# A two-sided transformer layer on one core: the attention context divided and rounded one chunk ahead in the output stage, and two items moved up in VectorE's order in the projection stage

## The edit

In the output stage, `divide` for a chunk goes from the early part of VectorE's step to the end of the step before (and ahead of the loop for the first chunk); ScalarE rounds the context at the start of its step, ahead of all eight gelu blocks, where it was behind the sixth; `context_low` goes into VectorE's first two rounds of the gelu loop. In the projection stage, VectorE takes the low halves of `x2nT` one gelu block earlier, and `bias_tile(j, 1)` goes ahead of the gate and the first residual tile. No operation is added, removed or resized.

```diff
 # project_phase, vector
-                for b in range(5):
+                for b in range(4):
                     if front:
                         dve_gelu_lo(dve, f, i, b)
...
                     for k in range(KD):
                         take_lo(dve, f, x2nT, k, j, x2_hi_s, x2_lo_s)
-                for b in range(5, FB):
+                for b in range(4, FB):
...
                     if ahead:
                         next_apply(i, t)
+                if back:
+                    bias_tile(j, 1)
                 if front:
                     dve_gate(dve, f, i)
...
                 tile(0)
-                if back:
-                    bias_tile(j, 1)
                 if ahead:
                     for k in range(KD):
                         take_lo(dve, f, f.xnT, k, i + 1, f.xn_hi_s, f.xn_lo_s)
 # output_phase, scalar
-                if front:
-                    for b in range(TT + 2):
-                        act_gelu(act, f, i, b)
                 if ahead:
                     wait(act, proj_s, j * TT)
                     for k in range(KD):
                         act.wait_ge(context_s, j * KD + k + 1)
                         act.activation(contextT[0][:, k, :], context[:, k, :], ACT.Copy).then_inc(context_hi_s, 1)
                 if front:
-                    for b in range(TT + 2, FB):
+                    for b in range(FB):
                         act_gelu(act, f, i, b)
 # output_phase, vector
                     if ahead and b < KD:
-                        divide(j, b)
+                        if b == 0:
+                            wait(dve, proj_s, j * TT)
+                        context_low(j, b)
                     if load and b == KD:
                         invert(j + 1)
-                if ahead:
-                    wait(dve, proj_s, j * TT)
-                    for k in range(KD):
-                        context_low(j, k)
                 if front:
                     dve_gelu_lo(dve, f, i, FB - 2)
...
                         take_lo(dve, f, f.xnT, k, j, f.xn_hi_s, f.xn_lo_s)
+                if load:
+                    for k in range(KD):
+                        divide(j + 1, k)
                 if front:
                     dve_residual(dve, f, i, 3, f.x_res)
             invert(0)
+            for k in range(KD):
+                divide(0, k)
             run(dve, step)
```

## The computation

```python
def reference(x, Wq, bq, Wk, bk, Wv, bv, Wo, bo, router_w, w1, b1, w2, b2):
    x = x + 0.5 * ffn(layernorm(x), router_w, w1, b1, w2, b2)
    x = x + attn(layernorm(x), Wq, bq, Wk, bk, Wv, bv, Wo, bo)
    return x + 0.5 * ffn(layernorm(x), router_w, w1, b1, w2, b2)

def attn(x, ...):
    q, k, v = proj(Wq, bq), proj(Wk, bk), proj(Wv, bv)
    q, k = rope(q), rope(k)
    scores = einsum('bhqd,bhkd->bhqk', q, k) * HD ** -0.5
    ctx = einsum('bhqk,bhkd->bhqd', softmax(scores), v)
    return ctx @ Wo.T + bo

def ffn(x, ...):
    p = topk(softmax(x @ router_w), 2); p = p / sum(p)
    return (gelu(x @ w1 + b1) @ w2 + b2) * sum(p)
```

## Baseline

| what | before |
|---|---|
| time, median of 3 runs (lowest to highest) | 3898.76 us (3898.41 to 3899.72) |
| the profiled execution: its own time, its span | 3902.35 us, 3900.4 us |
| TensorE (PE) busy | 3769.5 us, 97% |
| VectorE (DVE) busy | 3441.6 us, 88% |
| ScalarE (ACT) busy | 2567.2 us, 66% |
| GpSimd (POOL) busy | 577.1 us, 15% |
| mean granted TensorE clock | 0.982 |

### Its profile

How to read it: one execution, slowest core, us unless ns; L and a number is a source line. 1 busy time by engine, 2 the same in 40 slices (tenths; PEclk the granted TensorE clock), 3 DMA queues, 4 the chain that set the end, 5 groups by cost and what they waited for, 6 DMA issues and landing times. The chain is left out here.

```text
span 3900.4 us, 116390 instructions
## 1 busy us (share of the span) xinstructions
PE 3769.5 (97%) x48544; PEld 2138.0 (55%) x48544; DVE 3441.6 (88%) x6372; ACT 2567.2 (66%) x3016; POOL 577.1 (15%) x971
## 2 busy tenths in 40 slices
PE   7999996999999999999999999999999999789999
PEld 6888883344444444444444444444444444278888
DVE  6988986899999999999999999999999999267776
ACT  5454551477777777777777777777777777644554
POOL 3677676000000000000000000000000000011111
PEclk9999997899999999999999999999999999889999
DMA  3333334311111111111111111111111100022221
GB/s 101 109 122 114 113 105 119 48 24 40 40 24 40 29 35 36 31 37 29 37 27 40 37 27 40 27 37 35 32 37 29 27 8 21 27 73 72 72 79 43
DMA packets 165807, 197.41 MB, mean 51 GB/s; under 512 B 27552, under 2 KB 127904, under 8 KB 165408
## 3 DMA queue, kind: packets, MB, share of 16 engines
q1 hardware_dynamic: 165408, 191.36, 18.4%
HBM read 114.50 MB, written 76.02 MB: 49 GB/s over the span
## 5 line engine op out<-in xcount | busy, mean ns | idle before, releaser
L1179 DVE TENSOR_REDUCE b_maxes<-b_banks 128x1 f32<-128x512 f32 x4096 | 2542.3, 682 | 143.1 <-PE b_banks L1039 46.5
L1152 ACT ACTIVATE b_probs<-b_banks 128x1024 f32<-128x1024 f32 x2048 | 1984.0, 1021 | 728.0 <-PE b_banks L1109 722.2
L1039 PE MATMUL b_banks<-b_k_stack,b_q_stack 96*32 96x512 bf16 x16384 | 1488.1, 385 | 30.3 <-DMA b_k_stack<-qk_dram 18.9
L1109 PE MATMUL b_banks<-b_q_stack,b_k_stack 99*32 99x512 bf16 x16384 | 1264.0, 379 | 2.2 <-ACT b_probs L1152 1.8
L1059 PE MATMUL b_banks<-b_probs,b_v 128*32 128x512 f32 x8192 | 1070.8, 593 | 0.6 <-ACT b_probs L1152 0.6
L1039 PEld LDWEIGHTS b_banks<-b_k_stack,b_q_stack 96*32 96x32 bf16 x16384 | 470.4, 95 | 914.0 <-DVE b_maxes L1179 397.2
L1109 PEld LDWEIGHTS b_banks<-b_q_stack,b_k_stack 99*32 99x32 bf16 x16384 | 475.4, 97 | 415.1 <-ACT b_probs L1152 22.3
L1016 POOL TENSOR_TENSOR b_shift_parts<-b_shift,b_one 128x16 bf16<-128x16 f32 x64 | 14.1, 221 | 2585.4 <-DVE b_shift L1182 2585.4
L1059 PEld LDWEIGHTS b_banks<-b_probs,b_v 128*32 128x32 f32 x8192 | 268.5, 111 | 192.2 <-ACT b_probs L1152 1.6
L194 PE MATMUL c_banks<-w_w_hi,c_hT_hi 128*128 128x256 f32 x512 | 148.4, 290 | 3.4 <-issue 2.1
L194 PE MATMUL a_banks<-w_w_hi,a_hT_hi 128*128 128x256 f32 x512 | 149.2, 291 | 2.2 <-DVE a_hT_lo L328 2.2
(11 more groups left out here) (160 smaller groups left out, 3943.5 us busy)
## 6 DMA issues: line engine op xcount, KB each, us to landing
qk_dram<-a_parts SPq DMA_DIRECT2D x16, 1536.0 KB, 6.0
b_q_stack<-qk_dram SPq DMA_DIRECT2D x90, 256.0 KB, 4.2
b_k_stack<-qk_dram SPq DMA_DIRECT2D x90, 256.0 KB, 4.2
v_dram<-a_v_sb SPq DMA_DIRECT2D x16, 1024.0 KB, 4.4
b_v<-v_dram SPq DMA_DIRECT2D x64, 256.0 KB, 4.1
ctx_dram<-b_ctx_sb SPq DMA_DIRECT2D x64, 256.0 KB, 3.1
b_q_stack<-b_shift_t SPq DMA_DIRECT2D x768, 1.0 KB
a_x_in<-x SPq DMA_DIRECT2D x16, 512.0 KB, 3.8
```

Of the source, the lines that this page charges most:

```text
L1039: last = pe.matmul(bank[VW * c:VW * (c + 1), :], q_stack[0:SR, qat + VW * c:qat + VW * (c + 1)], k_stack[0:SR, kat:kat + CH], start=True, ...
L1109: last = pe.matmul(banks[VW * c:VW * (c + 1), j, :], k_stack[:, kat + VW * c:kat + VW * (c + 1)], q_stack[:, qat:qat + CH], start=True, st ...
L1152: act.activation(probs[:, kb % 2, 2 * half:2 * half + 2, :], banks[:, 2 * half:2 * half + 2, :], ACT.Exp, scale=SCORE_SCALE).then_inc(exp_ ...
L1179: dve.reduce_max(maxes[:, pair, piece:piece + 1], bank_of(n, place), axis=X).then_inc(freed_s, 1)
```

## Timing with the edit

The kernel needs nearly the same time, 0.32% more.

The changed kernel takes 3914.45 us (median of 6 runs, 3910.91 to 3915.54) beside 3900.27 us for the kernel before (median of 6 runs): a ratio of 1.0032, 95% interval 1.0022 to 1.0042. It is slower by 14.2 us, where 3891 us was forecast.

A forecast was written before the change was run, and what follows sets the result against it. The prediction took TensorE to set the pace in both outer stages, so only its waits could go: 3898.8 - 8 (output stage), with nothing for the projection stage, gave 3891 us, range 3884 to 3898 us.

The forecast's parts named there:

- Reordering does not shorten that stretch: Projection stage, VectorE's gapless work from gate to xnT's low halves: moving the bias counts nothing, minus 3 to plus 2 us.
- The output stage: Output stage: rounding at the step's head ends TensorE's 12 waits for the context's low halves, 0.67 us each; minus 8 us.
- The way to the slower side that the prediction named: Projection stage: VectorE idles 0.5 us before the moved bias in 16 chunks, output gain lost; 3907 us, slower's chance 0.05.

## Review

### Why the prediction was wrong

The main cause of the slower time is the bias of the second tile, moved ahead of the gate: alone it made the kernel 21.8 us slower. It lets GpSimd start that tile's rotation (the position step of queries and keys) earlier, and the rotation then runs beside VectorE instructions that had been clear of it. The main one is the multiplication a_combine, 128x8 elements, in the gate, which makes the factor of the residuals: it went from 0.17 to 0.92 us in nearly every chunk (median over 16: 166 ns before, 916 ns after). So the low halves of xnT, the next chunk's input, came about 0.9 us later (0.75 us of a_combine and 0.10 of a_top_prob, the small product ahead of it); TensorE's transposes, which it reached a little earlier than before, waited for them 1.4 us in each of 14 chunks, 20.1 us in all, where the kernel before shows no such wait. The third and the last residual of a chunk also ran beside the rotation and took 1.43 and 1.49 us in place of 0.48. With the same order on VectorE, but GpSimd's rotation held back until the first residual was written, a_combine was at 0.17 us, that wait fell to 2.1 us, and the kernel was 4.8 us faster than before instead of 21.8 us slower. With the bias between the gate and the first residual, so that the gate was clear of the rotation but the third and last residual as slow as with the bias ahead of the gate, the kernel was 5.2 us slower; so some 16 of the 21.8 us go with the gate.

The three parts of the change, each run alone, make the result: output stage -13.9 us, low halves +6.8 us, bias +21.8 us, together +14.7 us; measured together +14.2 us.

Point by point:

- "Reordering does not shorten that stretch", and therefore nothing was counted for the bias. This is the step that failed. It was right that VectorE has no gap there and that TensorE would only move its wait to the transposes; the wait for the bias did go, from 8.7 us in 16 waits to 3.2 us in 3. What failed is the assumption in it that the same instructions in another order take the same time. The stretch became about 0.9 us longer, by the work of another engine that the moved bias releases; counted at nothing, between minus 3 and plus 2 us, this move cost 21.8 us. The Trainium skill, "SBUF — State Buffer", section "Who interferes with whom", says that a VectorE instruction with two SBUF inputs contends with a GpSimd instruction that reads SBUF, and that issue order decides who is blocked. This case's traces agree: a_combine, whose inputs both lie in SBUF, took 0.92 us when it began 0.39 us behind the rotation, while the low halves of xnT, which read one input from PSUM, took 1.27 us for the two both beside the rotation, in the kernel before, and clear of it, in the changed one. With the bias put between the gate and the first residual, which then began 0.24 us ahead of the rotation, the residual took 0.48 us and the rotation 1.40 in place of 1.28 us.
- The low halves of the second input (x2nT, of which queries, keys and values are made), moved ahead of the fifth gelu block's low half, had no term in the sum at all. That move costs 6.8 us alone. ScalarE writes the gelu's full result to two places in turn and cannot write the seventh block before VectorE has read the fifth; VectorE read it later, ScalarE waited 0.9 us in each of 13 chunks, and the last low half came late for TensorE, which waited 11.4 us for it in 12 chunks. With three places and the same order the kernel took 3896.6 us in place of 3907.6 us.
- The output stage, where the context's rounding moved to the head of the step so that TensorE no longer waits for the context's low halves, was right in its mechanism and too small: 8 us were counted, 13.9 us were measured with that part alone. The term was the sum of TensorE's waits, 0.67 us in 12 chunks. But a wait in the profile begins at the modelled end of the last matmul, 0.4 us after its start, while matmuls in a row start every 0.23 us; from start to start the gap fell by 0.83 us. And there were 15 such waits, not 12: three more, of 0.54 us, stand in the kernel before under "issue", without a releaser, and are gone too. A chunk went from 29.04 us to 28.09 us (start of one chunk's c_xnT_hi to the next), 0.95 us in each of 15, 14.2 us. About 0.1 us of that chunk was not followed.
- The way to the slower side that the prediction named, VectorE idle ahead of the moved bias, was not the one: with the bias's move alone VectorE came to it without a gap. In the whole change it does stand there, 0.67 to 0.73 us in 12 chunks; but the three parts run alone add up to the whole within 0.5 us, so nothing of its own is to be seen of this.

What stays open: what the late residuals cost by themselves, and why the third buffer place (3896.6 us) ended a little below the kernel before. That holding the rotation (3897.4 us) did so goes with TensorE's wait for the second tile's bias, which went from 8.7 to 3.2 us as the prediction had it, while the new wait for the low halves of xnT was only 2.1 us; the held rotation also left the second tile's product with the cosine at 0.68 us in place of 1.10, so what the order alone would give is not shown.

### What to carry to other kernels

Before an instruction is moved up, ask what it releases on the other engines and what that will run beside: its own duration is not the only one that the new order sets. A VectorE instruction that grew from 0.17 to 0.92 us shows in the profile as busy time and not as a wait, so compare the duration of each instruction, and the totals of busy time, as well as the waits. Before an instruction is moved back, look for the buffer that it frees, and count the places of that buffer.

### What the runs showed of the hardware

What running beside GpSimd cost went by how much of the rotation was left, and hardly by the size of the VectorE instruction. With the bias's move alone, a_combine, with 8 elements a partition, began 0.39 us behind the rotation and took 0.91 us in place of 0.17; it ended at 305.83 + 0.91 = 306.74 us, 0.03 us after the rotation (305.44 + 1.27 = 306.71 us). The last a_y, with 256 elements, began 0.07 us behind the next rotation and took 1.50 us in place of 0.48; it ended at 322.04 us, 0.28 us after that rotation (321.76 us). With the rotation held back the last a_y began 0.66 us behind it and took 0.91 us, and again ended 0.28 us after it (310.63 and 310.35 us). These ends are what a VectorE instruction would show that cannot go on before GpSimd's has ended. The reductions and reciprocals of the gate stayed at 0.16 to 0.18 us beside it.
